# The second gate clamped on GpSimd, every down projection in three passes, two gate-folded expert groups, one store

**Profile.** The page is one execution under the profiler, slowest core; times in us unless marked ns, Lnnn a source line. Parts: engine busy times, 40 slices in busy tenths (PEclk is TensorE's granted clock), DMA queues, the critical chain, the costliest instruction groups (busy, mean ns, idle before and its releaser), DMA issues.

```text
span 155.9 us, 3369 instructions; the slowest of 8 cores (154.8 to 155.9 us)
## 1 busy us (share of the span) xinstructions
PE 150.0 (96%) x979; PEld 138.8 (89%) x979; DVE 105.0 (67%) x230; ACT 98.3 (63%) x174; POOL 64.0 (41%) x50
## 2 busy tenths in 40 slices
PE   6899999999999999999999999999999999999983
PEld 6798988898998989988898998899999999999983
DVE  0346546972067620576269847799999999999963
ACT  3536565479376595866596265976888886856220
POOL 2112093399999599999999100000000000000400
PEclk9999999999999999999999999999999999999999
DMA  3999999999996000499995008999999200000001
GB/s 50 202 303 319 326 336 318 341 315 328 325 367 229 11 0 0 128 335 296 296 321 211 0 6 196 296 306 323 342 323 367 83 0 0 0 4 0 0 2 38
DMA packets 8338, 29.78 MB, mean 191 GB/s; under 512 B 1024, under 2 KB 1664, under 8 KB 7808
## 3 DMA queue, kind: packets, MB, share of 16 engines
q1 hardware_dynamic: 8032, 29.30, 58.8%
q10 hardware_dynamic: 288, 0.26, 0.7%
HBM read 29.43 MB, written 0.13 MB: 190 GB/s over the span
## 4 chain that ended last, share of the span: by engine, by line
PE 84%; DVE 5%; DMA 5%; issue 2%; ACT 1%; SPq 1%; POOL 0%; DVEq 0%; ACTq 0%; POOLq 0%
PE bank L1206 6%; PE bank L1207 6%; PE bank L1215 6%; DMA x_rest<-x 5%; PE bank L945 5%; PE bank L947 5%; PE bank L946 5%; PE bank L1049 5%; PE bank L1050 5%; PE bank L1056 5%; PE bank L999 5%; PE bank L1030 5%; PE bank L1228 4%; PE bank L1072 3%; PE bank L973 3%; PE bank L1236 3%
## 5 line engine op out<-in xcount | busy, mean ns | idle before, releaser
L705 DVE TENSOR_TENSOR gu_lo<-gu,we_hi 128x768 fp32r<-128x768 f32 x24 | 26.2, 1094 | 0.0
L476 POOL TENSOR_TENSOR down<-down,gates 128x768 f32<-128x768 f32 x1 | 1.9, 1851 | 58.0 <-PE bank L1215 58.0
L547 ACT ACTIVATE we_hi<-gu 128x768 fp32r<-128x768 f32 x32 | 25.3, 846 | 0.0
L1206 PE MATMUL bank<-we_hi,h_hi 128*128 128x384 f32 x64 | 22.8, 356 | 0.0
L1207 PE MATMUL bank<-gu_lo,h_hi 128*128 128x384 f32 x64 | 21.6, 338 | 0.0
L406 POOL TENSOR_TENSOR probs<-probs,row_inv 128x512 f32<-128x512 f32 x16 | 16.4, 1052 | 4.7 <-DVE row_inv L728 4.7
L1215 PE MATMUL bank<-we_hi,h_lo 128*128 128x384 f32 x64 | 16.4, 338 | 0.0
L659 ACT ACTIVATE ht_hi<-bank 128x384 fp32r<-128x384 f32 x15 | 7.4, 491 | 14.1 <-PE bank L1228 14.0
L732 DVE TENSOR_TENSOR pt_lo<-bank,pt_hi 128x512 fp32r<-128x512 f32 x16 | 10.7, 688 | 7.5 <-ACT pt_hi L510 7.3
L890 DVE SCALAR_TENSOR_TENSOR hidden<-bank,routing,silu_g 128x96 f32<-128x96 f32 x64 | 15.8, 313 | 0.0
L502 ACT ACTIVATE probs<-bank,neg_max 128x512 f32<-128x512 f32 x16 | 11.0, 687 | 7.6 <-DVE neg_max L723 7.6
(11 more groups left out here) (141 smaller groups left out, 363.3 us busy)
## 6 DMA issues: line engine op xcount, KB each, us to landing
gu<-experts SPq DMA_DIRECT2D x16, 768.0 KB, 14.7
down<-experts SPq DMA_DIRECT2D x16, 384.0 KB, 14.9
wvo<-wvo SPq DMA_DIRECT2D x4, 1024.0 KB, 10.7
wqk<-wqk SPq DMA_DIRECT2D x7, 512.0 KB, 10.5
wmod_b<-wmod SPq DMA_DIRECT2D x1, 768.0 KB, 9.5
wqk<-wqk SPq DMA_DIRECT2D x2, 256.0 KB, 7.7
wmod_shift_a<-wmod SPq DMA_DIRECT2D x1, 256.0 KB, 5.7
wmod_scale_a<-wmod ACTq DMA_DIRECT2D x1, 256.0 KB, 5.9
```

Of the source, the lines that this page charges most:

```text
L547: nc.scalar.activation(we_hi[n % EARLY][:, part, :], gu[n % PLACES][:, part, :], ACT.Copy).then_inc(we_hi_done[part], 1)
L705: nc.vector.tensor_tensor(gu_lo[n % PLACES][:, part, :], gu[n % PLACES][:, part, :], we_hi[n % EARLY][:, part, :].bitcast(F32), ALU.subtra ...
L1206: nc.tensor.matmul(bank_cols, h2_hi[:, c, :], we_hi[n % EARLY][:, part, cols], start=(c == 0), stop=False)
```

**Timings so far.**

| what | value |
|---|---|
| time, median of 3 runs | 158.35 us |
| time of the profiled execution | 157.4 us |
| its span, slowest core | 155.9 us |
| TensorE busy | 150.0 us (96%) |
| VectorE busy | 105.0 us (67%) |
| ScalarE busy | 98.3 us (63%) |
| GpSimd busy | 64.0 us (41%) |
| VectorE busy from 104 to 144 us | 40.0 of 40 us |
| TensorE busy from 104 to 144 us | 40.0 of 40 us |
| mean granted TensorE clock of that core | 0.998 |

**Reference program.**

```python
gb = (2 * (gb >= 0) - 1) * jnp.maximum(jnp.abs(gb), 0.25)
...
h = _layernorm(x) * (1 + ca) + sa
x = x + ga * attention(h, Wqkv, Wout)
h = _layernorm(x) * (1 + cb) + sb
# experts: top 8 of 64 router logits, softmax of these eight as weights, and
#   sum over the eight of  weight * (silu(h @ gate_proj[e]) * (h @ up_proj[e])) @ down_proj[e]
x = x + gb * experts(h)
```

**Modification.**

- The clamp of the second gate (four elementwise instructions on 128x256) goes from VectorE, where it stood just before `weigh(0)`, to GpSimd, where it starts once the up product of group 1 is done.
- Group 15 gets the three-pass down product like all others, with a high part from ScalarE and two more subtractions on VectorE (`low_down(15)`, `ht_low(15)`). `low_down(14)` moves from behind `weigh(13)` to behind `weigh(14)`.
- Groups 14 and 15, not 15 alone, have the gate folded into their down weights by GpSimd, which now starts after 11 up products and not after 15. Their products are summed in one bank of their own.
- The final addition is one instruction of 256 columns and not two of 128, and there is one store and not two.

```diff
-SPLIT_DOWN = 15
-FOLDED = 1
+FOLDED = 2
...
+            def clamp_second_gate():
+
+                g = gates[:, 1, :]
+                pool.wait_ge(gates_done, 1)
+                pool.wait_ge(rows_copied, 2)
+                pool.wait_ge(up_ready, 2)
+                nc.gpsimd.tensor_scalar(gate_sign[:], g, 0.0, 0.5, ALU.is_ge, ALU.subtract).then_inc(gate_step, 1)
+                pool.wait_ge(gate_step, CLAMP_STEPS - 1 + 1)
+                nc.gpsimd.tensor_tensor(gate_size[:], gate_sign[:], g, ALU.mult).then_inc(gate_step, 1)
+                pool.wait_ge(gate_step, CLAMP_STEPS - 1 + 2)
+                nc.gpsimd.tensor_scalar(gate_size[:], gate_size[:], 0.5 * GATE_MIN, 4.0, ALU.max, ALU.mult).then_inc(gate_step, 1)
+                pool.wait_ge(gate_step, CLAMP_STEPS - 1 + 3)
+                nc.gpsimd.tensor_tensor(g, gate_sign[:], gate_size[:], ALU.mult).then_inc(gates_done, 1)
...
+            clamp_second_gate()
             pool.wait_ge(gates_done, 2)
-            pool.wait_ge(up_ready, EG - 1)
+            pool.wait_ge(up_ready, EG - EARLY)
             for n in range(EG - FOLDED, EG):
...
             def high_down(n):
-                act.wait_ge(down_loaded[n], 16)
+                if n < EG - FOLDED:
+                    act.wait_ge(down_loaded[n], 16)
+                else:
+                    act.wait_ge(down_gated, n - (EG - FOLDED) + 1)
...
-                if n == 13:
-                    high_down(14)
+                if n in (13, 14):
+                    high_down(n + 1)
...
             for n in range(EG + 1):
-                if n == 0:
-                    for step in range(CLAMP_STEPS):
-                        clamp_gate(1, step)
                 if 1 <= n <= EG:
                     weigh(n - 1)
                 if n == 12:
                     low_down(10)
+                if n in (15, 16):
+                    low_down(n - 1)
                 if EARLY <= n + 3 < EG:
                     low(n + 3, GATE)
-                if LAG_T <= n < SPLIT_DOWN + LAG_T:
+                if n >= LAG_T:
                     ht_low(n - LAG_T)
...
                 if n == 14:
                     low_down(13)
-                    low_down(14)
...
             dve.wait_ge(down_done, EG - FOLDED)
             nc.vector.tensor_tensor(moe_gated[:], down_bank[:, 0:DIM], gates[:, 1, :], ALU.mult).then_inc(moe_gated_done, 1)
+            ht_low(EG - 1)
             dve.wait_ge(moe_gated_done, 1)
             nc.vector.tensor_tensor(base[:], moe_gated[:], x1[:], ALU.add).then_inc(base_done, 1)
             dve.wait_ge(base_done, 1)
-            for half in range(DC):
-                cols = slice(half * P, (half + 1) * P)
-                dve.wait_ge(tail_half_done, half + 1)
-                nc.vector.tensor_tensor(y[:, cols], tail_bank[half][:, 0:P], base[:, cols], ALU.add).then_inc(y_done, 1)
+            dve.wait_ge(tail_done, 1)
+            nc.vector.tensor_tensor(y[:], tail_bank[:, 0:DIM], base[:], ALU.add).then_inc(y_done, 1)
...
-            def contract_folded(n):
-
-                pe.wait_ge(down_gated, n - (EG - FOLDED) + 1)
-                pe.wait_ge(ht_done, n + 1)
-                pe.wait_ge(silu_done, EG - 1)
-                for half in range(DC):
-                    for k in range(FT):
-                        col = k * DIM + half * P
-                        last = nc.tensor.matmul(tail_bank[half][:, 0:P], ht[n % 2][:, k, :], down[n % PLACES][:, col:col + P],
-                                                start=(k == 0), stop=(k == FT - 1))
-                    last.then_inc(tail_half_done, 1)
```

More of the change, by code:

```diff
@@ L88, in place_down @@
         def place_down(n):
-            if n >= SPLIT_DOWN:
-                down[n] = sb(ctx, f"down{n}", [P, PART])
-                return
             with ExitStack() as raw:
@@ L186, in build_program @@
         hidden = [sb(ctx, f"hidden{i}", [P, GF]) for i in range(2)]
-        ht = [sb(ctx, f"ht{i}", [P, FT, P]) for i in range(2)]
         place_down(8)
@@ L202, in build_program @@
         shift_bank, scale_bank = out_bank, head_bank
-        tail_bank = (logit_bank, gate_bank[0])
+        tail_bank = logit_bank
         cond_loaded, x_own_loaded = sem("cond_loaded"), sem("x_own_loaded")
@@ L232, in build_program @@
         v_half_ready, o_half_hi_done, o_half_lo_done = sem("v_half_ready"), sem("o_half_hi_done"), sem("o_half_lo_done")
-        tail_half_done = sem("tail_half_done")
+        tail_done = sem("tail_done")
         wo_scaled, x1_done, xt2_act_ready = sem("wo_scaled"), sem("x1_done"), sem("xt2_act_ready")
@@ L393, in _ @@
                 load_experts(n)
-            for half in range(DC):
-                cols = slice(half * P, (half + 1) * P)
-                sp.wait_ge(y_done, half + 1)
-                sp.dma_start(y_out[:, cols], y[:, cols]).then_inc(stored, 16)
-            sp.wait_ge(stored, 32)
+            sp.wait_ge(y_done, 1)
+            sp.dma_start(y_out, y[:]).then_inc(stored, 16)
+            sp.wait_ge(stored, 16)
         @block.gpsimd
@@ L549, in high_down @@
             def high_down(n):
-                act.wait_ge(down_loaded[n], 16)
+                if n < EG - FOLDED:
+                    act.wait_ge(down_loaded[n], 16)
+                else:
+                    act.wait_ge(down_gated, n - (EG - FOLDED) + 1)
                 if n >= EARLY:
                     act.wait_ge(down_done, n - EARLY + 1)
-                nc.scalar.activation(down_hi[n % EARLY][:], down[n][:], ACT.Copy).then_inc(down_hi_done, 1)
+                nc.scalar.activation(down_hi[n % EARLY][:], down[n % PLACES][:], ACT.Copy).then_inc(down_hi_done, 1)
             act.dma_start(cond[:], cond_in).then_inc(cond_loaded, 16)
@@ L657, in ht_copy @@
                     act.wait_ge(down_done, n - 1)
-                dst = ht_hi[n % 2] if n < SPLIT_DOWN else ht[n % 2]
-                nc.scalar.activation(dst[:].rearrange("p k t -> p (k t)"), ht_bank[n % 2][:, 0:GF], ACT.Copy).then_inc(ht_done, 1)
+                nc.scalar.activation(ht_hi[n % 2][:].rearrange("p k t -> p (k t)"), ht_bank[n % 2][:, 0:GF], ACT.Copy).then_inc(ht_done, 1)
             def silu(n):
@@ L709, in low_down @@
                 dve.wait_ge(down_hi_done, n + 1)
-                nc.vector.tensor_tensor(down_lo[n][:], down[n][:], down_hi[n % EARLY][:].bitcast(F32),
+                nc.vector.tensor_tensor(down_lo[n % PLACES][:], down[n % PLACES][:], down_hi[n % EARLY][:].bitcast(F32),
                                         ALU.subtract).then_inc(late_down_lo_done, 1)
@@ L756, in copy_gate, with clamp_first_gate @@
                 nc.vector.tensor_copy(gates[:, i, :], src).then_inc(rows_copied, 1)
-            def clamp_gate(i, step):
-                g = gates[:, i, :]
+            def clamp_first_gate(step):
+                g = gates[:, 0, :]
                 if step == 0:
-                    dve.wait_ge(rows_copied, i + 1)
+                    dve.wait_ge(rows_copied, 1)
                     nc.vector.tensor_scalar(gate_sign[:], g, 0.0, 0.5, ALU.is_ge, ALU.subtract).then_inc(gate_step, 1)
@@ L766, in clamp_gate @@
                 elif step == 2:
-                    dve.wait_ge(gate_step, i * 3 + 2)
+                    dve.wait_ge(gate_step, 2)
                     nc.vector.tensor_tensor(gate_size[:], gate_size[:], g, ALU.max).then_inc(gate_step, 1)
                 else:
-                    dve.wait_ge(gate_step, i * 3 + 3)
+                    dve.wait_ge(gate_step, CLAMP_STEPS - 1)
                     nc.vector.scalar_tensor_tensor(out=g, in0=gate_sign[:], scalar=2.0, in1=gate_size[:],
@@ L814, in _ @@
                     if g == 0 and j < 2:
-                        clamp_gate(0, 2 * j)
-                        clamp_gate(0, 2 * j + 1)
+                        clamp_first_gate(2 * j)
+                        clamp_first_gate(2 * j + 1)
                     if g + 1 < HG:
@@ L1224, in transpose_hidden @@
                     pe.wait_ge(ht_done, n - 1)
-                    if n - 2 < SPLIT_DOWN:
-                        pe.wait_ge(ht_lo_done, n - 1)
+                    pe.wait_ge(ht_lo_done, n - 1)
                 for k in range(FT):
@@ L1229, in transpose_hidden, with contract @@
                 last.then_inc(ht_ready, 1)
-            def contract_split(n):
+            def contract(n):
+                folded = n >= EG - FOLDED
+                dst = tail_bank if folded else down_bank
+                first, final = (EG - FOLDED, EG - 1) if folded else (0, EG - FOLDED - 1)
                 wait_low_down(pe, n)
@@ L1235, in contract_split @@
                     cols = slice(k * DIM, (k + 1) * DIM)
-                    nc.tensor.matmul(down_bank[:, 0:DIM], ht_hi[n % 2][:, k, :], down_hi[n % EARLY][:, cols], start=(n == 0 and k == 0), stop=False)
-                    nc.tensor.matmul(down_bank[:, 0:DIM], ht_hi[n % 2][:, k, :], down_lo[n][:, cols], start=False, stop=False)
```

(20 more changed lines are left out.)

**Predicted.** The prediction took TensorE to bound the expert stage, with VectorE just behind. Losses of 2.5 us less gains of 1.4 us gave about +1 us on usual times near 158 us: 159.0 us, range 156.9 to 160.6.

**Outcome.** Run time went up by 1.4%.

The kernel after takes 159.83 us (median of four runs, 159.69 to 160.05); the kernel before 158.04 us (median of four, 157.64 to 161.81). The ratio is 1.0136, 95% interval 1.0117 to 1.0156: about 2.1 us slower, outside the measurement's uncertainty. Medians are over all runs, while ratios and counts of cores leave out runs in which a single core or a whole die was clearly slower than in the others, as in the 161.81 us. The forecast time was 159.0 us, a rise of about 1 us.

A forecast was written before the change was run, and what follows sets the result against it.

The forecast's parts named there:

- Gains of about 1.4 us: Expert stage's start and end: no clamp before the first weighing, no 0.48 us wait, nine passes, one addition; alone 157.0 us.
- A standstill of VectorE of 2.8 us from two multiplications: Near 130.5 us: two GpSimd multiplications, one behind the other, each with a VectorE subtraction due, stop VectorE for 2.8 us.
- The clamp on GpSimd costs VectorE 1 us: Near 101 us: the clamp on GpSimd holds up VectorE about 1 us more, eating its 0.8 us earlier start.
- Slack of 0.95 us, so a wait of about 2 us: At group 10: VectorE some 3 us late against 0.95 us between weighing's end and transposes, so TensorE waits about 2 us.
- The sum, +2.5 us of losses: Whole kernel: TensorE's wait of about 2 us plus about 0.5 us seen from group 15's added VectorE work; less 1.4 gains.
- The strongest way to the other side: At the gate multiplications: GpSimd and VectorE interleave, VectorE loses under 1 us, and the kernel takes 156.8 us.

**Why the direction was right and the size wrong.**

**The main cause of the slowdown** is the pair of gate multiplications on GpSimd (128x768 each), started near 130 us. With both cut to 8 columns in 256 and all else of the change kept, the kernel took 157.27 us, ratio 0.9919 to the kernel before, against 1.0136 with them: 3.4 us. They act in two steps. First, each held up one subtraction of VectorE (2.32 and 2.13 us instead of 0.94): the two engines took turns, each for a whole instruction. TensorE waited 1.92 us for the weighing of group 10, and its transposes came 2.08 us late. Second, at the end of that idle time or up to 1.5 us behind it the granted clock fell from 1.00 to 0.50 for some 3 us on three cores of the profiled run. In the four runs 14 of 32 cores have the lower mean clock that goes with it (0.986 to 0.989), at least three in each run, and the time is that of the slowest core. With TensorE kept busy by 15 unneeded matmuls during the same wait, no core's clock fell there and the ratio was 1.0055: the clock was 1.3 us by these ratios, and 1.1 us by the cores of one run with and without the fall. The Trainium skill, page "TensorE: Matmul & The Clock Gate", section "Part 1: The HAM clock gate", says that the gate sets the clock by how busy TensorE has been recently, at 1.2 GHz when idle. The runs agree: the fall came after 1.92 us of idleness on some cores, and after 0.73 us on none.

Point by point:

- **Gains of about 1.4 us** (no clamp ahead of the first weighing, no wait of 0.48 us behind low_down(14), nine split passes instead of the 1.56 us float32 product, one addition): right in total, not shown term by term. The kernel with small multiplications is faster than the kernel before by 0.0081 of 158 us, 1.3 us. That is net of the work added to VectorE for group 15, which the forecast had charged with 0.5 us.
- **A standstill of VectorE of 2.8 us from two multiplications**, read from one that had cost 0.95 us late in the kernel before: right, 2.57 us measured. With the gate folded into one group alone it was 1.37 us, and the wait 0.73 us.
- **The clamp on GpSimd costs VectorE 1 us:** wrong. VectorE's lead over the kernel before was 0.69 us at the first weighing and 0.50 us at 129 us, so the clamp can have cost it some 0.2 us. With the clamp back on VectorE, TensorE's waits grew by the 0.4 us of the kernel before.
- **Slack of 0.95 us, so a wait of about 2 us:** the wait was 1.92 us, but that is partly luck. Of the slack, 0.36 us is the time from the end of a weighing (136.50) to the transposes that it releases (136.86), so only 0.59 us could be used up: 2.57 - 0.59 = 1.98 us. The forecast's slack, 0.36 us too large, and the lead of VectorE, which it counted as 0.8 us although TensorE had gained 0.6 us too (group 9's transposes start at 131.28 and not at 131.90), made the wait too small; the 1 us for the clamp and the 0.2 us too many of standstill made it too large, and the errors cancelled.
- **The sum, +2.5 us of losses:** this is the step that failed. It put 2.0 us for TensorE's wait and 0.5 us for the added work of VectorE near the end, took the wait as the whole price of TensorE's idleness, and put the clock at nothing. The multiplications alone cost 3.4 us: 2.1 us by the late transposes and 1.3 us by the clock. The 0.5 us for the added work was not seen as a wait of TensorE on the slowest core. Less the gains of 1.3 us that is the 2.1 us measured; with the clock held up by the unneeded matmuls it was 0.9 us (ratio 1.0055), near the forecast. Read from traces alone, the terms are 2.1 us, 1.1 us for the clock, and 0.5 us that also the cores without a fall lose behind these transposes, against the kernel with small multiplications (17.52 us to the final addition where that one takes 17.06); the 0.5 us is not attributed, and the total of 3.7 us lies within the uncertainty of the 3.4.
- **The strongest way to the other side**, that the two engines interleave and VectorE loses under 1 us: they do take turns, but instruction by instruction, so each turn of GpSimd cost VectorE 1.2 to 1.4 us.

What stays open: why some cores' clocks fell and others' did not after the same wait, which was 1.92 to 1.94 us on all eight cores of the profiled run. A fall can also come without this wait, but rarely: in 20 runs of the kernel before, mean clocks under 0.99 stand on two single cores and, in one run, on one whole die.

**What to carry to other kernels.**

Moving work to an engine that is idle is not free where it takes turns with a busy one: compare the length of the other engine's instructions beside it with that elsewhere, and set the hold-up against the slack, with the time from one engine's end to the other's start taken off. Where TensorE is dense and comes to stand for 2 us, look at the granted clock of all cores in the microseconds behind it; here the clock added 1.1 to 1.3 us to a delay of 2.1 us. What follows for a next version, and no run here has tried it: GpSimd's multiplications would go where VectorE has no subtraction of two SBUF tensors due, or in pieces small enough to fit the slack.

**What the runs showed of the hardware.**

- One wait of 1.92 us in an otherwise dense TensorE stream was followed by a fall of the clock on 14 of 32 cores, and on 14 of 32 again with the clamp back on VectorE; with the same stretch filled by matmuls, and with a wait of 0.73 us, on none of 72 each. When the fall set in differed. On core 1 the wait ended at 136.44 us and the clock was already 0.75 from 136 to 137 and 0.50 from 137 on; on core 2 the wait ended at 136.86 us and the clock was still 1.00 from 137 to 138, then 0.65, 0.50 and 0.57.
- A VectorE subtraction that reads PSUM and one SBUF tensor kept its 0.54 us while GpSimd was at work. So did the one of the kernel before that started at 144.53 us (0.56 us), under a GpSimd multiplication from 144.16 to 146.01. Those that read two SBUF tensors waited.
- GpSimd's spans contain its own waiting: the two multiplications of 128x768 spanned 4.37 us together, where one alone took 1.85 us. The four clamp instructions of 128x256 spanned 1.08 to 1.60 us each; how much of that is waiting no run shows.
